# Product 2 of a graph network: two 256-column matmuls per tile pair become one of 512 columns, and the residual adds both halves of the bank

## The chip, the core and the metric

The kernel runs on one core of a Trainium2 chip. Its time is the device time of one execution in microseconds (us), as the median of several runs. A core has a matrix engine (TensorE, PE in the profile; its weight loads are PEld), a vector engine (VectorE, DVE), a scalar engine (ScalarE, ACT), GpSimd (POOL) and a queue engine (SyncE, SP). They run side by side and wait for each other through semaphores. PE writes only to PSUM, which has 8 banks of 512 float32 columns on 128 partitions.

## The reference

Four layers follow each other on x of 2048 rows and 256 features, with an adjacency matrix of 2048 by 2048:

```
x = x + gnn0(layernorm(x), adj)      # norm_adj @ relu(norm_adj @ (x W1) + b1) W12 + b12
x = x + moe0(layernorm(x))           # 16 experts, the best 2 of each row, then a layernorm
x = x + gnn1(layernorm(x), adj)      # relu((adj + I normalised) @ x @ W)
x = x + moe1(layernorm(x))           # 8 experts, the best 2 of each row
norm_adj = d^-1/2[:, None] * adj * d^-1/2[None, :]
```

The first graph layer multiplies twice by the adjacency matrix. "Product 1" is the first of the two. "Product 2" is the second: `norm_adj @ (relu(...) W12)`, 2048 x 2048 times 2048 x 256. Only product 2 is changed here. The product of the second graph layer uses the same helper, and keeps its form.

## The kernel before

**Numbers split in two.** Products with the adjacency matrix keep nearly full float32 accuracy by splitting each operand into a high part, rounded to PE's fast float32 format (fp32r), and a low part, the rest. A product is three matmuls: high by high, high by low, low by high. The features X are kept as two tiles, `Xhi` and `Xlo`, each [128, 16, 256]: 16 row tiles j of 128 rows and 256 features.

**Product 2 by units.** The adjacency matrix lies in SBUF (`AT`, 16 x 16 tiles of 128 x 128). A unit is 8 of these tiles, 1024 columns. For each unit ACT makes the high part (`a_hi`, L674), DVE makes the low part by a subtraction (`a_lo`, L1052), and PE uses both (`rows_times`, L1533). There are two buffers for each part (`Uhi`, `Ulo`), used in turn: ACT and DVE can be one to two units ahead of PE, no more. In product 2 of layer 0 there are 32 units: 4 that cover the output rows 0 and 1 (`first_rows`), then 28 for the rows n = 2 to 15, two units (h = 0, 1) a row. In this text a "row" n of the product is a row tile of 128 rows. PE's weights are the adjacency tile, the features stream past; each pair of output row m and feature tile j takes two matmuls of 256 columns with the same weights (`Xhi`, L1538, and `Xlo`, L1539) and one with the low part of the weights (L1543). All three add into the first 256 columns of the output row's bank; the other 256 columns of that bank are not used.

**What follows each row.** When PE has finished a row m, `residual` (L1072) on DVE scales it by the degrees and adds it to R (L1077), takes the statistics of the new row (L1083, L1084) and the variance (L1085). POOL raises it to the power -0.5 (`sigma`, L450), DVE makes the shift (`shift`, L1090), ACT writes the normalised row (`xn_out`, L695), PE turns it (`gate_x`, L1556) and multiplies it by the gate (`gate_y`, L1566). At n = 6, 9, 11, 13 and 15 DVE also picks the best experts of a batch of rows (`route_a`, L1093), and one row later computes their slots (`route_b`, L1119). At n = 8 and n = 11 ACT splits the first weights of the experts (L867, L872), and DVE their low parts at n = 10, 11, 13 and 14 (L1178, L1184). POOL then sends the rows to the experts (L496).

**The order of each engine is written out.** Each engine has its own program, executed in order. In row n (`rows`, L1187 for DVE, L716 for ACT, L499 for POOL, L1599 for PE):

- DVE: `a_lo` of the first unit, `residual` of row n-1, `a_lo` of the second unit, `shift` of row n-1, then routing and the weights' low parts where they are due.
- ACT: `a_hi` of both units, the gate's copy of row n-2, `xn_out` of row n-1, the exponentials of the routing, the weights' high parts.
- PE: the three kinds of matmuls of the first unit, `gate_y`, the ranks of the routing, the second unit, `gate_x` of row n-1.

An `a_hi` waits for the buffer (`hi_free`), an `a_lo` for its high part (`ahi`) and its buffer (`lo_free`). After the last row `counts` makes the table by which the experts' stage runs; SP loads the second expert's weights after the last unit (L359), and ACT fetches the first tile of sorted rows (L960).

**Where things lie.** `Xhi` and `Xlo` lie one behind the other, 16 KB a partition each. While the degrees are summed at the start (`row_sums`), two helpers use the last part of this space, which is filled last: `red` the end of `Xlo`, and `fold[0]` the end of `Xhi`.

Of the kernel before, what the change touches and what calls it, by code (L numbers as in the profile page):

```python
# [5 lines left out]
F32 = mybir.dt.float32  # L6
F32R = mybir.dt.float32r
# [3 lines left out]
ALU = mybir.AluOpType  # L11
# [4 lines left out]
P = 128  # L16
# [4 lines left out]
def moe_gnn_kernel(nc, x, adj_cols, wgcn1, bgcn1, wgcn12, bgcn12, wg0, bg0, w1_0, b1_0, w2_0, b2_0, gamma, beta,  # L21
                   wgnn, wg1, w1_1, b1_1, w2_1, b2_1, out):

    N, D = out.shape[0] - P, out.shape[1]
    KD = D // P
    NT = N // P
    WIDE = 512
    NB = N // WIDE
    UB = WIDE // P
# [27 lines left out]
    with ctx:  # L57
# [4 lines left out]
        def sb(name, shape, dt, at=None):  # L62
            size = 1
            for s in shape[1:]:
                size *= s
            size *= 2 if dt == BF16 else 4
            off = top[0] if at is None else at
            t = nc.alloc_sbuf_tensor_at(name, shape, dt, offset=off)
            end = (off + size + 63) // 64 * 64
            if at is None:  # L70
                top[0] = end
            return t, end

        def lasting(name, shape, dt):
            return sb(name, shape, dt)[0]

        R_off = base
        R = lasting("R", [P, NT, D], F32)
# [18 lines left out]
        deg, vare, dis, rstd = to_pow[:, 0:2, :], to_pow[:, 2, :], powers[:, 0:2, :], powers[:, 2, :]  # L97
# [30 lines left out]
        def in_set(name, shape, dt):  # L128
            t, cur[0] = sb(name, shape, dt, at=cur[0])
            return t  # L130
# [1 line left out]
        SLOT = N * 4  # L132
        AT = in_set("AT", [P, NT, NT, P], F32)
        wide = cur[0]
        Xhi = in_set("Xhi", [P, NT, D], F32R)
        Xlo = in_set("Xlo", [P, NT, D], F32R)
        UNIT = 1024
        ring = cur[0]
        Uhi = [in_set(f"Uhi{s}", [P, UNIT], F32R) for s in range(2)]
# [4 lines left out]

        HT = sb("HT", [P, NB, KD, WIDE], F32, at=R_off)[0]
        red = sb("red", [P, 2 * UB, P], F32, at=ring - UB * D * 4)[0]
        fold = [sb(f"fold{s}", [P, UNIT], F32, at=at)[0] for s, at in enumerate((wide + NT * D * 4 - UNIT * 4, ring + 2 * UNIT * 4))]
        xnT1 = sb("xnT1", [P, KD, WIDE], F32, at=zone - UNIT * 4)[0]
        cur[0] = ring + 2 * UNIT * 4
        ids_e = in_set("ids_e", [P, EMAX], I32)  # L150
# [49 lines left out]
        PS = ctx.enter_context(nc.psum_tensor("PS", [P, 8, BANK], F32))  # L200
# [36 lines left out]
        def o_bank(l, n):  # L237
            return n if l == 1 and n < UB else O_PS[l][n % UB]

        def rows_done(l, n):  # L240
            return ROWS[l] + max(2 * n + 2, 2 * LEAD[l])
# [3 lines left out]
        def S(name):  # L245
            if name not in names:
                names[name] = ctx.enter_context(nc.semaphore(name))
            return names[name]
# [751 lines left out]
        def _(dve):  # L1000
# [71 lines left out]
            def residual(l, n):  # L1072
                T = ORDER[l][n]
                if l == 0:
                    dve.wait_ge(S("lo_free"), rows_done(0, n))
                    dve.wait_ge(S("r_bias"), T // UB + 1)
                    dve.scalar_tensor_tensor(R[:, T, :], PS[:, o_bank(0, n), 0:D], dis[:, 0, T:T + 1], R[:, T, :],  # L1077
                                             ALU.mult, ALU.add).then_inc(S("res"), 1)
                else:
                    dve.wait_ge(S("relu3"), n + 1)  # L1080
                    dve.tensor_tensor(R[:, T, :], R[:, T, :], u_sb[:], ALU.add).then_inc(S("res"), 1)
                dve.wait_ge(S("res"), l * NT + n + 1)
                c.done(dve.bn_stats(stats[:, n % UB, :], R[:, T, :]))  # L1083
                c.done(dve.bn_aggr(mv[:, T, :], stats[:, n % UB, :]))  # L1084
                dve.tensor_scalar(vare[:, T:T + 1], mv[:, T, 1:2], LN_EPS, None, ALU.add).then_inc(S("vare"), 1)  # L1085
# [101 lines left out]
            def rows(l):  # L1187
                for n in range(LEAD[l], NT):
                    a_lo(ROWS[l] + 2 * n)
                    for m in ended(l, n):  # L1190
                        residual(l, m)
                    a_lo(ROWS[l] + 2 * n + 1)
                    if n == 5 + l:
                        dve.wait_ge(S("alo"), ROWS[l] + 2 * n)
                        dve.memset(Mcum[:, 0, :], 0.0).then_inc(S("m_zero"), 1)
                    for m in ended(l, n):
                        shift(l, m)
                    for b, at in enumerate(ROUTE_AT):
                        if n == at:
                            route_a(l, b)  # L1200
                        if n == at + 1:
                            route_b(l, b)
                    if l == 0 and n in (3, 5):
                        r_bias(2 if n == 3 else 3)
                    if n in (10, 11):
                        first_w1lo(l, n - 10)
                    if n in (13, 14):
                        first_w2lo(l, n - 13)
                residual(l, NT - 1)
                route_b(l, 4)  # L1210
                shift(l, NT - 1)
                route_a(l, 5)
                route_b(l, 5)
                counts(l)
# [233 lines left out]
        def _(pe):  # L1448
# [84 lines left out]
            def rows_times(l, n, pairs):  # L1533

                pe.wait_ge(S("ahi"), n + 1)
                for i, (m, j) in enumerate(pairs):
                    hi = Uhi[n % 2][:, i * P:(i + 1) * P]
                    pe.matmul(PS[:, o_bank(l, m), 0:D], hi, Xhi[:, j, :], start=(j == 0), stop=False)  # L1538
                    ins = pe.matmul(PS[:, o_bank(l, m), 0:D], hi, Xlo[:, j, :], start=False, stop=False)  # L1539
                ins.then_inc(S("hi_free"), 1)  # L1540
                pe.wait_ge(S("alo"), n + 1)
                for i, (m, j) in enumerate(pairs):
                    ins = pe.matmul(PS[:, o_bank(l, m), 0:D], Ulo[n % 2][:, i * P:(i + 1) * P], Xhi[:, j, :],  # L1543
                                    start=False, stop=(j == NT - 1))
                ins.then_inc(S("lo_free"), 1)

            def first_rows(q):
                pe.wait_ge(S("s2_lo"), UB * (q + 1))
                rows_times(0, U2 + q, [(m, j) for m in range(2) for j in range(q * UB, (q + 1) * UB)])
# [49 lines left out]
            def rows(l):  # L1599
                for n in range(LEAD[l], NT):  # L1600
                    if n >= UB + l:
                        pe.wait_ge(S("res"), l * NT + n - UB + 1)
                    for h in range(2):
                        rows_times(l, ROWS[l] + 2 * n + h, [(n, j) for j in range(h * NT // 2, (h + 1) * NT // 2)])
                        if h == 0:
                            for m in ended(l, n - 1):
                                gate_y(l, m)
                            for b, at in enumerate(ROUTE_AT):
                                if n == at + 1:
                                    rank(l, b)  # L1610
                    for m in ended(l, n):
                        gate_x(l, m)
                gate_y(l, NT - 2)
                rank(l, 4)
                gate_x(l, NT - 1)
                gate_y(l, NT - 1)
                rank(l, 5)
                total(l)

            def combine():  # L1620
# [23 lines left out]
                def four(u):  # L1644
                    pe.wait_ge(S("s3_lo"), 2 * u + 2)
                    rows_times(1, V0 + u, [(m, j) for m in range(UB) for j in (2 * u, 2 * u + 1)])
# [190 lines left out]
```

## Time and profile before

| | us |
|---|---|
| median of 3 runs | 1044.12 |
| lowest and highest | 1042.44 and 1047.08 |
| the profiled execution | 1044.56 |
| its span | 1042.8 |

The busy shares over the span are PE 90%, PEld 80%, DVE 60%, ACT 51% and POOL 37%. These are averages over stages with very different limits. Product 2 with what follows each row runs from about 156 us to 268 us after the span's start, a little over a tenth of it. PE matmuls overlap each other, so the duration of one is longer than the distance from its start to the next start; the second is what a matmul costs. Idle time in the rows is put down to the engine and line that released the wait.

### The profile page before, as it was taken

Reading aid. Unit: us, or ns where it says so; the run is one execution under the profiler, and the core shown is the slowest. Engines: PE = TensorE matmul, PEld = TensorE weight load, DVE = VectorE, ACT = ScalarE, POOL = GpSimd, SP = SyncE. Lnnn points to the kernel's source line nnn. Section 1 sums busy time; section 2 is a strip of 40 time slices with the busy share of each in tenths; the row PEclk is TensorE's granted clock in tenths of the full one; section 3 lists DMA queues with packets and bytes.
Section 4 is the critical chain, followed back from the end, with each engine's and each line's share of the span. In section 5 each row is a group of like instructions: output and inputs, shape, how many; then the busy total and the mean of one; then the engine's idle time right before and its main releaser. Section 6 shows DMA issues by size and latency. Waiting matters only on the chain. (4 is left out here: it accounts for less than half of the span.)

```text
span 1042.8 us, 21354 instructions
## 1 busy us (share of the span) xinstructions
PE 936.2 (90%) x6116; PEld 830.1 (80%) x6116; DVE 624.5 (60%) x1356; ACT 530.0 (51%) x951; POOL 390.2 (37%) x360
## 2 busy tenths in 40 slices
PE   7899999999679989999999476999869999999994
PEld 7457789999569878898988346899858999999993
DVE  7743556778546655666565366568836555555551
ACT  5233444445046765767565045554416656656641
POOL 3110001247524554545454322246633444344421
PEclk9899999999789999999999799999959999999997
DMA  9900010322656677666567290612274555255221
GB/s 374 377 1 1 0 62 31 102 78 89 218 185 187 189 211 240 203 192 173 133 209 222 65 413 29 217 48 79 87 241 140 145 150 151 41 148 150 41 44 29
DMA packets 82963, 148.49 MB, mean 142 GB/s; under 512 B 7696, under 2 KB 66448, under 8 KB 78736
## 3 DMA queue, kind: packets, MB, share of 16 engines
q1 hardware_dynamic: 57008, 115.42, 31.4%
q0 software_dynamic: 14016, 19.41, 10.5%
q10 hardware_dynamic: 11808, 12.10, 4.1%
q8 instruction: 60, 0.98, 0.4%
q14 instruction: 71, 0.58, 0.2%
HBM read 119.21 MB, written 27.69 MB: 141 GB/s over the span
## 5 line engine op out<-in xcount | busy, mean ns | idle before, releaser
L1753 PE MATMUL PS<-w2hi,hThi 128*128 (+1 forms) x608 | 178.3, 293 | 2.7 <-issue 2.7
L1755 PE MATMUL PS<-w2hi,hTlo 128*128 (+1 forms) x608 | 172.0, 283 | 0.0
L1754 PE MATMUL PS<-w2lo,hThi 128*128 (+1 forms) x608 | 172.0, 283 | 0.0
L1538 PE MATMUL PS<-Xhi,Uhi 128*128 128x256 f32 x512 | 131.3, 294 | 14.8 <-ACT Uhi L674 8.1
L1052 DVE TENSOR_TENSOR Ulo<-AT,Uhi 128x1024 fp32r<-128x1024 f32 x86 | 105.0, 1227 | 55.0 <-ACT Uhi L674 54.4
L1726 PE MATMUL PS<-w1hi,xThi 128*128 (+1 forms) x312 | 131.7, 422 | 5.9 <-DVE w1lo L1363 4.1
L1396 DVE TENSOR_TENSOR hrow<-PS,b_bc 128x512 f32<-128x512 f32 x152 | 102.6, 689 | 54.0 <-PE PS L1728 47.6
L572 POOL TENSOR_TENSOR w2lo<-raw,w2hi 128x1024 f32 (+1 forms) x44 | 108.1, 2516 | 64.7 <-issue 38.9
L936 ACT ACTIVATE hThi<-PS 128x512 fp32r<-128x512 f32 x152 | 84.7, 595 | 82.7 <-PE PS L1742 81.2
L1539 PE MATMUL PS<-Xlo,Uhi 128*128 128x256 f32 x512 | 126.4, 285 | 0.0
L1728 PE MATMUL PS<-w1hi,xTlo 128*128 (+1 forms) x312 | 124.5, 399 | 0.0
L1727 PE MATMUL PS<-w1lo,xThi 128*128 (+1 forms) x312 | 124.1, 398 | 0.0
L1404 DVE TENSOR_TENSOR hTlo<-PS,hThi 128x512 fp32r<-128x512 f32 x152 | 99.8, 687 | 33.7 <-ACT hThi L936 32.7
L1753 PEld LDWEIGHTS PS<-w2hi,hThi 128*128 128x128 f32 x608 | 116.3, 191 | 4.0 <-issue 4.0
L1754 PEld LDWEIGHTS PS<-w2lo,hThi 128*128 128x128 f32 x608 | 116.6, 192 | 0.0
L1755 PEld LDWEIGHTS PS<-w2hi,hTlo 128*128 128x128 f32 x608 | 116.4, 191 | 0.0
L1538 PEld LDWEIGHTS PS<-Xhi,Uhi 128*128 128x128 f32 x512 | 98.6, 193 | 18.0 <-issue 10.2
L564 POOL DMA_INDIRECT out_dram<-y_sb,idx_use x36 | 57.3, 1592 | 147.2 <-ACT y_sb L905 97.3
L564 POOL DMA_INDIRECT acc_d<-y_sb,idx_use x40 | 67.2, 1681 | 110.7 <-DVE y_sb L1379 74.4
L450 POOL TENSOR_TENSOR powers<-to_pow,half 128x1 f32<-128x1 f32 (+2 forms) x46 | 53.1, 1153 | 141.7 <-DVE to_pow L1085 93.8
L674 ACT ACTIVATE Uhi<-AT 128x1024 fp32r<-128x1024 f32 x86 | 88.9, 1049 | 24.1 <-PE PS L1500 14.0
L1539 PEld LDWEIGHTS PS<-Xlo,Uhi 128*128 128x128 f32 x512 | 98.8, 193 | 0.1
(200 smaller groups left out, 1824.3 us busy)
## 6 DMA issues: line engine op xcount, KB each, us to landing
raw<-in_L_ffn_W_dram SPq DMA_DIRECT2D x48, 1024.0 KB
AT<-in_adj_dram SPq DMA_DIRECT2D x32, 1024.0 KB, 14.4
b_bc<-in_L_ffn_b_dram SPq DMA_DIRECT2D x24, 512.0 KB, 4.7
xg<-xs_d ACTq DMA_DIRECT2D x82, 144.0 KB
R<-in_x_dram SPq DMA_DIRECT2D x8, 512.0 KB, 3.6
xs_d<-dummy SPq DMA_DIRECT2D x26, 144.0 KB, 2.8
b_bc<-in_L_ffn_b_dram SPq DMA_DIRECT2D x24, 128.0 KB, 5.8
out_dram<-R SPq DMA_DIRECT2D x16, 128.0 KB, 1.7
```

The source lines that it names most:

```text
L564: pool.indirect_dma_start(sum_d[l], bass.IndirectOffsetOnAxis(idx_use[:, odd:odd + 1], 0), y_sb[odd][:], None, bounds_check=N + P - 1, oob ...
L572: pool.tensor_tensor(w2lo[:, slot_w, 4 * q:4 * q + 4, :].rearrange("p a c d -> p (a c) d"), raw2[:, 4 * q:4 * q + 4, :], w2hi[:, slot_w, 4 ...
L1052: dve.tensor_tensor(unit_dst(Ulo[n % 2][:], n), unit_src(n), unit_dst(Uhi[n % 2][:].bitcast(F32), n), ALU.subtract).then_inc(S("alo"), 1)
L1396: dve.tensor_tensor(hrow[:, b * BANK:(b + 1) * BANK], PS[:, H_PS[b], :], bias, ALU.add).then_inc(S(f"h_biased{l}"), 1)
L1538: pe.matmul(PS[:, o_bank(l, m), 0:D], hi, Xhi[:, j, :], start=(j == 0), stop=False)
L1539: ins = pe.matmul(PS[:, o_bank(l, m), 0:D], hi, Xlo[:, j, :], start=False, stop=False)
L1726: pe.matmul(PS[:, H_PS[b], :], xThi[:, k, :], hi, start=(k == 0), stop=False)
L1727: pe.matmul(PS[:, H_PS[b], :], xThi[:, k, :], lo, start=False, stop=False)
L1728: ins = pe.matmul(PS[:, H_PS[b], :], xTlo[:, k, :], hi, start=False, stop=(k == KD - 1))
L1753: pe.matmul(yp, hThi[:, k, :], hi, start=(k == 0), stop=False)
L1754: pe.matmul(yp, hThi[:, k, :], lo, start=False, stop=False)
L1755: ins = pe.matmul(yp, hTlo[:, k, :], hi, start=False, stop=(k == HC - 1))
```

## The change

`Xhi` and `Xlo` become two halves of one tile `X` of [128, 16, 2, 256]: behind the 256 high values of a feature tile lie its 256 low values. In layer 0, `rows_times` makes one matmul of 512 columns with the weights of the high part, in place of two of 256 columns; its first half gives high by high, its second half high by low, in the two halves of the bank. The third matmul, with the low part of the weights, goes into the first half as before. `residual` then has two steps: the first half scaled and added to R, and, after a wait for it, the second half scaled and added to R. Layer 1 keeps its three matmuls, now with slices of `X`. `fold[0]` moves to the place just below `red`.

```diff
-        Xhi = in_set("Xhi", [P, NT, D], F32R)
-        Xlo = in_set("Xlo", [P, NT, D], F32R)
+        X = in_set("X", [P, NT, 2, D], F32R)
+        Xhi, Xlo = X[:, :, 0, :], X[:, :, 1, :]
...
-        fold = [sb(f"fold{s}", [P, UNIT], F32, at=at)[0] for s, at in enumerate((wide + NT * D * 4 - UNIT * 4, ring + 2 * UNIT * 4))]
+        fold = [sb(f"fold{s}", [P, UNIT], F32, at=at)[0] for s, at in enumerate((ring - UB * D * 4 - UNIT * 4, ring + 2 * UNIT * 4))]
...
                     dve.wait_ge(S("r_bias"), T // UB + 1)
                     dve.scalar_tensor_tensor(R[:, T, :], PS[:, o_bank(0, n), 0:D], dis[:, 0, T:T + 1], R[:, T, :],
+                                             ALU.mult, ALU.add).then_inc(S("res_half"), 1)
+                    dve.wait_ge(S("res_half"), n + 1)
+                    dve.scalar_tensor_tensor(R[:, T, :], PS[:, o_bank(0, n), D:2 * D], dis[:, 0, T:T + 1], R[:, T, :],
                                              ALU.mult, ALU.add).then_inc(S("res"), 1)
...
                     hi = Uhi[n % 2][:, i * P:(i + 1) * P]
-                    pe.matmul(PS[:, o_bank(l, m), 0:D], hi, Xhi[:, j, :], start=(j == 0), stop=False)
-                    ins = pe.matmul(PS[:, o_bank(l, m), 0:D], hi, Xlo[:, j, :], start=False, stop=False)
+                    if l == 0:
+                        ins = pe.matmul(PS[:, o_bank(l, m), :], hi, X[:, j, :, :].rearrange("p s d -> p (s d)"),
+                                        start=(j == 0), stop=False)
+                    else:
+                        pe.matmul(PS[:, o_bank(l, m), 0:D], hi, Xhi[:, j, :], start=(j == 0), stop=False)
+                        ins = pe.matmul(PS[:, o_bank(l, m), 0:D], hi, Xlo[:, j, :], start=False, stop=False)
```

## Rows read from the trace of the kernel before

**Rows 1.** Waits from 155 to 272 us: who waited for whom, us, times, longest.

```profile
DVE R L1077 <- PE PS L1543: 2.4, 3, 1.5
```

**Rows 2.** Windows over rows 2 to 8 and 9 to 15: busy us, clock, DMA.

```profile
171.00:217.00 46.00, 46.00 (x391) 45.68 (x389) 32.48 (x83) 22.50 (x32) 12.07 (x14) 1.00 0.23 76
217.00:268.00 51.00, 46.82 (x397) 45.90 (x396) 44.26 (x138) 22.20 (x35) 32.51 (x29) 1.00 0.24 83
```

**Rows 3.** Timeline, PE weight loads that waited at the start of rows 9 and 12.

```profile
217.41 0.18 PEld L1538 LDWEIGHTS PS<-Xhi,Uhi 128*128 128x128 f32 x1 [0.64 <-issue]
...
240.01 0.19 PEld L1538 LDWEIGHTS PS<-Xhi,Uhi 128*128 128x128 f32 x1 [2.45 <-issue]
```

**Rows 4.** Timeline, DVE over row 4: start us, us, engine, line, idle before.

```profile
183.54 1.23 DVE L1052 TENSOR_TENSOR Ulo<-AT,Uhi 128x1024 fp32r<-128x1024 f32 x1 [0.48 <-ACT Uhi L674]
184.68 0.48 DVE L1077 SCALAR_TENSOR_TENSOR R<-PS,powers,R 128x256 f32<-128x256 f32 x1
185.19 0.43 DVE L1083 BATCH_NORM_STATS2 stats<-R 128x6 f32<-128x256 f32 x1
...
185.87 0.15 DVE L1085 TENSOR_SCALAR to_pow<-mv 128x1 f32<-128x1 f32 x1
185.95 1.23 DVE L1052 TENSOR_TENSOR Ulo<-AT,Uhi 128x1024 fp32r<-128x1024 f32 x1
187.61 0.16 DVE L1090 SCALAR_TENSOR_TENSOR nshift<-mv,powers 128x1 f32<-128x1 f32 x1 [0.43 <-POOL powers L450]
189.39 1.23 DVE L1052 TENSOR_TENSOR Ulo<-AT,Uhi 128x1024 fp32r<-128x1024 f32 x1 [1.62 <-ACT Uhi L674]
```

**Rows 5.** Timeline, POOL and ACT in the same row.

```profile
186.20 1.37 POOL L450 TENSOR_TENSOR powers<-to_pow,half 128x1 f32<-128x1 f32 x1 [4.48 <-DVE to_pow L1085]
...
187.81 0.60 ACT L695 ACTIVATE xrA<-R,nshift,powers 128x256 f32<-128x256 f32 x1 [2.56 <-DVE nshift L1090]
188.31 1.04 ACT L674 ACTIVATE Uhi<-AT 128x1024 fp32r<-128x1024 f32 x1
```

**Rows 6.** Timeline, the three residuals that waited for PE.

```profile
171.68 0.48 DVE L1077 SCALAR_TENSOR_TENSOR R<-PS,powers,R 128x256 f32<-128x256 f32 x1 [1.52 <-PE PS L1543]
...
191.06 0.48 DVE L1077 SCALAR_TENSOR_TENSOR R<-PS,powers,R 128x256 f32<-128x256 f32 x1 [0.45 <-PE PS L1543]
...
197.48 0.48 DVE L1077 SCALAR_TENSOR_TENSOR R<-PS,powers,R 128x256 f32<-128x256 f32 x1 [0.45 <-PE PS L1543]
```

**Rows 7.** Timeline, PE at the end of a unit's high part in product 2.

```profile
205.57 0.28 PE L1538 MATMUL PS<-Xhi,Uhi 128*128 128x256 f32 x1
205.69 0.28 PE L1539 MATMUL PS<-Xlo,Uhi 128*128 128x256 f32 x1
205.81 1.12 PE L1543 MATMUL PS<-Xhi,Ulo 128*128 128x256 f32 x8
```

**Rows 8.** Timeline, PE in product 1, matmuls of 512 columns.

```profile
125.11 0.40 PE L1499 MATMUL PS<-Uhi,Xhi 128*128 128x512 f32 x1
125.34 0.39 PE L1500 MATMUL PS<-Uhi,Xlo 128*128 128x512 f32 x1
125.57 0.40 PE L1499 MATMUL PS<-Uhi,Xhi 128*128 128x512 f32 x1
```

**Rows 9.** Timeline, DVE and POOL behind the last residual.

```profile
268.03 0.15 DVE L1085 TENSOR_SCALAR to_pow<-mv 128x1 f32<-128x1 f32 x1
...
268.40 0.98 POOL L496 DMA_INDIRECT xs_d<-xrB,slot  x1 [0.30 <-DVE to_pow L1085]
...
270.06 0.16 DVE L1090 SCALAR_TENSOR_TENSOR nshift<-mv,powers 128x1 f32<-128x1 f32 x1 [0.44 <-POOL powers L450]
```

**Rows 10.** Timeline, PE and SP after the last `xn_out`.

```profile
270.91 0.69 PE L1556 MATMUL PS<-ident,xrB 128*128 128x128 f32 x2 [3.44 <-ACT xrB L695]
...
271.25 0.43 SPq L360 DMA_DIRECT2D b_bc<-in_L_ffn_b_dram  x1
```

**Rows 11.** Window right after PE's 3.44 us of idle time (columns as in rows 2).

```profile
270.00:272.00 2.00, 0.69 (x2) 0.29 (x2) 0.16 (x1) 0.97 (x2) 1.18 (x3) 0.51 0.29 104
```

## The prediction, made before the changed kernel ran

> **What bounds the kernel now.** I read the page first (PE busy 90% of the span), then the waits and the windows of the stretch in which product 2 runs, then the timelines of each engine in it. The page invites the thought that PE is the bound and that fewer matmuls help. The waits of the stretch say otherwise: of the 16 residuals only 3 waited for PE, 2.4 us in all [rows 1]. The windows divide the stretch. In rows 2 to 8 PE is busy 46.00 of 46.00 us and DVE 32.48; in rows 9 to 15 DVE is busy 44.26 of 51 us and PE has holes [rows 2]. PE waits at the start of row 9 (0.64 us) and of row 12 (2.45 us) [rows 3].
>
> The reader should see in the timelines why: a loop goes round once a row without PE. The low part of a row's first unit starts; the residual starts 1.14 us later, the statistics 0.51 us after it, the variance ends at 186.02; POOL raises it to a power, and the shift starts at 187.61, 1.59 us after the variance; ACT writes the normalised row at 187.81, makes the next high part from 188.31 to 189.35, and DVE starts the next low part at 189.39 [rows 4, 5]. One turn is 189.39 - 183.54 = 5.85 us. The low part of the second unit (1.23 us) lies inside the 1.59 us of POOL [rows 4]. PE needs for a plain row the distance between two residuals that PE released: 197.48 - 191.06 = 6.42 us [rows 6]. So in plain rows PE leads by 0.45 us (the two waits in rows 6), and where routing or weight splitting is added to DVE or ACT the loop is longer than PE's row. The loop's slack behind PE is thus at most half a microsecond, and none from row 7 on, where no residual waits any more.
>
> **The change part by part.**
>
> *Removed on PE: 256 matmuls and 256 weight loads.* There are 16 x 16 pairs. Two matmuls of 256 columns start 0.12 us apart, so a pair takes 0.24 us; the eight low ones follow at the same pace [rows 7]. *Added: 256 matmuls of 512 columns.* Product 1 has these, of the same type: starts 0.23 us apart [rows 8]. Saved 0.01 us a pair, with the two digits of the timeline 0.00 to 0.02; taken 0.0095. A unit has 8 pairs: 0.076 us a unit (bounds 0 and 0.16), 0.15 a row, 2.4 us over 32 units, if all of it counted (bounds 0 and 5).
>
> The Trainium skill ("TensorE: Matmul & The Clock Gate", Back-to-back issue gap) gives two rules that differ from this row. Its isolated gap, the columns at full clock and 2.5 ns, would save 2.5 ns a pair, an estimate of 0.6 us over 256 pairs. Its sustained figure of about 131 ns for 512 columns would save 109 ns a pair, an estimate of 28 us of PE time. The 0.23 us of product 1 contradicts the second, and the 0.12 us for 256 columns is wider than the first would have it; by either only PE's lead would change, not the loop that I find to be the bound.
>
> *Added on DVE: 16 scaled additions, each after a wait for the one before it.* The first half's addition is followed by the second half's like the statistics are now: an instruction of 0.48 us, a wait, and the next start 0.51 us after the first [rows 4]. Same shape, same bank, so 0.515 us each (other residuals show 0.51 and 0.52), 8.2 us in all. Nothing hides it: in each row it stands between the loop's low part and its variance. Queued behind the waiting instruction are the statistics, the second unit's low part and the shift; ACT's next high part waits for the shift, and PE for that. Bounds: without any cost of the wait an instruction of this length is followed 0.09 us before its end (the low part of 1.23 us, the residual 1.14 later [rows 4]), so 0.39; above, 0.60.
>
> The Trainium skill ("VectorE: DVE Perf Modes", The DRAIN you can't avoid) says that a semaphore between two instructions of this engine costs nothing extra. The rows do not agree: 1.14 us behind an instruction of 1.23 without a wait, 0.51 behind one of 0.48 with a wait. By the page's rule the sixteen would cost an estimate of 6.2 us and not 8.2, and the forecast would be 2 us lower.
>
> *The loop against PE, row by row.* I carry both lags, positive for later. Residual 0 waits for PE now, and PE comes 4 units x 0.076 = 0.3 us earlier: -0.3. Residuals 0 to 3 add 4 x 0.515: +1.8 before residual 4. Residual 4 waited 0.45 for PE and now comes behind it: the loop's lag there is 1.8 - 0.45, and after it 1.85. Residual 5 the same: 1.85 - 0.45 + 0.515 = 1.9. A plain turn is now 5.85 + 0.515 = 6.37, PE's row 6.42 - 0.15 = 6.27: the loop is the bound in plain rows too. From row 7 on each residual adds its 0.515 in full: residuals 6 to 15 are ten, 5.15. Sum before the end: -0.3 + 16 x 0.515 - 0.9 = +7.0.
>
> *The end of the stretch.* The last variance ends at 268.18; by the usual 1.59 us the shift would start at 269.77, but POOL is still sending rows, and it starts at 270.06 [rows 9]. Those sends start earlier in the loop, before the last residual, so 0.3 us of the last addition is covered: +6.7. Everything behind it hangs on that shift: ACT's last row, PE's turn of it, and SP's loads for the second expert, which start 0.4 us behind [rows 10]. All of it moves by the same amount, and then the experts' stage.
>
> *Moved: X interleaved, fold[0] elsewhere.* The instructions keep their number and their sizes; reads and writes stay runs of 256 values. Both places of fold[0] are filled after the degrees are known. Cost 0, bounds -0.3 and +0.3. Layer 1 unchanged: 0.
>
> **Sum.** The profiled execution of 1044.56 us becomes 1051.3. It lies 0.44 above the median of 1044.12, so against that median 1050.8; I say 1051.
>
> **The rivals.**
>
> *PE sets the pace after all.* If POOL or ACT had play in each row that I do not see, the additions would be hidden and only PE's saving would count: 1044.1 - 2.4 = 1041.7, not slower. It decides if the loop has over 0.5 us of slack a row. For it: PE is busy 46 of 46 us up to 217 [rows 2]. Against it: that busy time contains a lead of 0.45 at most, and from 217 us PE itself waits.
>
> *Only the second half pays.* Up to row 7 the additions hide behind PE, which gives 16 units x 0.076 = 1.2 us; from residual 8 on 8 x 0.515 = 4.1 are paid, less 0.3 at the end: +2.6, 1046.7. It needs plain rows to be PE-bound at 6.27 against a turn of 6.37, so a turn would have to be only 0.1 us shorter than I read, but also rows 3 and 7, where PE has no such reserve, to swallow their additions.
>
> *The clock falls in a hole.* PE's hole at row 12 grows from 2.45 us [rows 3]: the loop adds 0.515 and PE itself comes 0.15 earlier, and a wait that row 11 does not fully pass on adds to it, so 3.1 to 3.5. The one idle time of 3.44 us in the stretch is followed by a granted clock of 0.51 of full speed (1.2 in place of 2.4 GHz) [rows 10, 11], while behind 2.45 us it stayed at 1.00 [rows 2]. At half the clock a row of PE takes about 12.6 us in place of 6.3, but the clock would come back within the row or two; half a row lost is 3.2, of which row 13's routing covers about 1: +2 on top, 1053.
>
> *The wide matmul is no cheaper than two.* Then PE's lead of 0.3 is missing and nothing else: 1051.3. It is inside the forecast.
>
> **How the numbers follow.** The forecast 55%, with its own range 1049 to 1053; only the second half 22%; PE sets the pace 8%; the clock 15%. What a measurement can tell from no change is 0.5%, 5.2 us, so the border is 1049.3. Faster by more than that needs under 1038.9, which no case reaches: 3% for what I overlook. Same: PE's pace without those 3, the 22%, and some 6% of the forecast's lower side: 33%. Slower: 64%. The range reaches down to the second rival's case and up past the clock's: 1045 to 1054.5.
>
> **What would show it.** Right: L1538 has 256 matmuls of 512 columns in this stretch with starts 0.23 apart; two additions a residual, 0.51 to 0.52 apart; no residual from 2 on waits for PE; PE's weight loads wait at the start of most rows; the shift of the last row at about 276.8. Wrong: additions that wait for PE in plain rows, a last shift before 273, or a time under 1047.

## The result, and the profile after

| | before | after |
|---|---|---|
| median, us (9 runs each) | 1046.04 | 1050.90 |
| lowest to highest | 1042.44 to 1047.79 | 1049.79 to 1054.02 |
| profiled execution, its span | 1044.56, 1042.8 | 1050.77, 1049.1 |

The ratio of the times is 1.0059, with a 95% interval of 1.0044 to 1.0075: the change costs 6.2 us (4.6 to 7.8). The two medians alone differ by 4.9 us, which lies in that interval. The forecast was 1051.0, with a range of 1045 to 1054.5. The kernel with 256 fewer matmuls is the slower one.

**The waits.** The list of who waited for whom from 155 to 280 us, after. It answers to [rows 1]; the columns are total us, times, longest.

```profile
PE PS L1542 <- ACT Uhi L674: 8.7, 7, 3.1
...
DVE R L1077 <- PE PS L1550: 1.4, 1, 1.4
```

Only residual 0 still waits for PE. The two waits of 0.45 us in [rows 6] are gone, and PE now waits seven times for the high part (8.7 us in all), against three times before (3.2 us).

**The windows.** The same two stretches as in [rows 2].

```profile
171.00:217.00 46.00, 44.15 (x269) 38.65 (x268) 36.03 (x91) 18.84 (x30) 10.73 (x12) 1.00 0.22 73
217.00:268.00 51.00, 43.46 (x265) 36.99 (x264) 42.77 (x126) 22.75 (x34) 30.34 (x26) 1.00 0.22 77
```

In the first, PE no longer fills the stretch (44.15 of 46) and DVE has 3.6 us more. The granted clock stayed at 1.00 of full speed.

**The loop.** DVE over row 4, after; it answers to [rows 4].

```profile
184.37 1.23 DVE L1052 TENSOR_TENSOR Ulo<-AT,Uhi 128x1024 fp32r<-128x1024 f32 x1 [0.49 <-ACT Uhi L674]
185.51 0.48 DVE L1077 SCALAR_TENSOR_TENSOR R<-PS,powers,R 128x256 f32<-128x256 f32 x1
186.03 0.48 DVE L1080 SCALAR_TENSOR_TENSOR R<-PS,powers,R 128x256 f32<-128x256 f32 x1
186.54 0.43 DVE L1086 BATCH_NORM_STATS2 stats<-R 128x6 f32<-128x256 f32 x1
...
187.22 0.15 DVE L1088 TENSOR_SCALAR to_pow<-mv 128x1 f32<-128x1 f32 x1
187.30 1.23 DVE L1052 TENSOR_TENSOR Ulo<-AT,Uhi 128x1024 fp32r<-128x1024 f32 x1
188.96 0.16 DVE L1093 SCALAR_TENSOR_TENSOR nshift<-mv,powers 128x1 f32<-128x1 f32 x1 [0.43 <-POOL powers L450]
190.74 1.23 DVE L1052 TENSOR_TENSOR Ulo<-AT,Uhi 128x1024 fp32r<-128x1024 f32 x1 [1.62 <-ACT Uhi L674]
```

The second addition starts 0.52 us after the first and the statistics 0.51 after it; everything later keeps its distances. One turn is 190.74 - 184.37 = 6.37 us, against 5.85 before.

**PE.** The timeline at the end of a unit, after, and a weight load of row 12. They answer to [rows 7] and [rows 3].

```profile
205.81 1.07 PE L1542 MATMUL PS<-X,Uhi 128*128 128x512 f32 x4
206.72 1.11 PE L1550 MATMUL PS<-X,Ulo 128*128 128x256 f32 x8
207.68 0.52 PE L1573 MATMUL PS<-wgate,xnT 128*128 128x16 f32 x4
...
243.59 1.67 PEld L1542 LDWEIGHTS PS<-X,Uhi 128*128 128x128 f32 x8 [3.30 <-issue]
```

The view starts in the middle of a unit, so four wide matmuls of the eight are seen. They take 206.72 - 205.81 = 0.91 us, 0.228 each; the eight narrow ones take 0.12 each. A pair costs 0.228 in place of 0.24. The 3.30 us before row 12 are idle time of the weight loads; PE's matmuls idled 3.09 us there.

**The end.** DVE and POOL behind the last residual, and SP's first load behind it; they answer to [rows 9] and [rows 10].

```profile
274.14 0.15 DVE L1088 TENSOR_SCALAR to_pow<-mv 128x1 f32<-128x1 f32 x1
...
274.00 0.97 POOL L496 DMA_INDIRECT xs_d<-xrB,slot  x1 [0.30 <-issue]
275.00 0.62 POOL L450 TENSOR_TENSOR powers<-to_pow,half 128x1 f32<-128x1 f32 x1
...
275.66 0.16 DVE L1093 SCALAR_TENSOR_TENSOR nshift<-mv,powers 128x1 f32<-128x1 f32 x1
...
276.84 0.43 SPq L360 DMA_DIRECT2D b_bc<-in_L_ffn_b_dram  x1
```

The last shift starts 5.60 us later than before. The stage itself began 0.40 us earlier in this execution (the last copies of product 1, L1059, start at 155.84 and not 156.24), so product 2 with its rows takes 6.00 us longer: 119.82 in place of 113.82.

### The profile page after: what moved, and what is told of

Its sections match the earlier page's. It is cut to its first block and busy times, and to the rows that moved or that the text cites. A ratio compares the mean times of both kernels' runs of the same rounds, so it can differ in the third digit from the quotient of the medians.

```text
span 1049.1 us, 20858 instructions
## 1 busy us (share of the span) xinstructions
PE 936.1 (89%) x5860; PEld 817.0 (78%) x5860; DVE 631.7 (60%) x1372; ACT 529.1 (50%) x951; POOL 391.1 (37%) x360
## 5 line engine op out<-in xcount | busy, mean ns | idle before, releaser
L1749 PE MATMUL PS<-ident,hrow 128*128 128x128 f32 x608 | 84.3, 275 | 5.6 <-ACT hrow L925 4.7
L1749 PEld LDWEIGHTS PS<-ident,hrow 128*128 128x128 f32 x608 | 68.1, 141 | 12.0 <-ACT hrow L925 11.7
L1550 PE MATMUL PS<-X,Ulo 128*128 128x256 f32 x512 | 73.9, 288 | 3.3 <-DVE Ulo L1052 3.3
L1545 PE MATMUL PS<-X,Uhi 128*128 128x256 f32 x256 | 65.8, 295 | 10.5 <-DVE X L1260 5.4
## 6 DMA issues: line engine op xcount, KB each, us to landing
AT<-in_adj_dram SPq DMA_DIRECT2D x32, 1024.0 KB, 14.8
```

Of the source, the lines that this page charges most:

```text
L1749: ins = pe.transpose(PS[:, HT_PS[b], k * P:(k + 1) * P], hrow[:, cc * P:(cc + 1) * P], ident)
```

## The experiments

Each run from e1 on is timed in 5 rounds against the kernel before on the same chip. "Rows" is the distance from the start of the last copies of product 1 (L1059 in the kernel before) to the start of the last shift, in the one profiled execution. It is the finer measure of this stage, and blind to what comes later: e1 and e8, which are the same kernel up to row 12, agree within 0.03 us that far. The two measures can differ by some 4 us (e10: +6.29 in the rows, 2.2 us by the times), so where only the rows are given, the reading rests on one trace each.

| run | rows, us | against before | time ratio, 95% interval |
|---|---|---|---|
| before | 113.82 | | |
| after | 119.82 | +6.00 | 1.0059 (1.0044 to 1.0075) |
| e1_wide_only | 114.31 | +0.49 | 0.9993 (0.9981 to 1.0005) |
| e2_one_more_add | 120.13 | +6.31 | 1.0054 (1.0036 to 1.0071) |
| e3_layout_only | 113.75 | -0.07 | 1.0006 (0.9992 to 1.0020) |
| e4_half_early | 120.00 | +6.18 | 1.0051 (1.0030 to 1.0071) |
| e8_wide_filled | 112.99 | -0.83 | 1.0002 (0.9985 to 1.0020) |
| e7_two_more_adds | 129.68 | +15.86 | 1.0142 (1.0118 to 1.0165) |
| e5_before_ahead | 113.17 | -0.65 | 1.0007 (0.9990 to 1.0024) |
| e6_after_ahead | 116.26 | +2.44 | 1.0012 (0.9998 to 1.0027) |
| e9_before_pool_lows | 120.16 | +6.34 | 1.0092 (1.0071 to 1.0114) |
| e10_after_pool_lows | 120.11 | +6.29 | 1.0021 (1.0006 to 1.0036) |
| e11_wide_pool_lows | 116.28 | +2.46 | 1.0048 (1.0028 to 1.0068) |
| e12_before_w2_late | 111.98 | -1.84 | 0.9969 (0.9956 to 0.9982) |

### The change taken apart: e1, e2, e3

```diff
 # e1, from after
-                                             ALU.mult, ALU.add).then_inc(S("res_half"), 1)
-                    dve.wait_ge(S("res_half"), n + 1)
-                    dve.scalar_tensor_tensor(R[:, T, :], PS[:, o_bank(0, n), D:2 * D], dis[:, 0, T:T + 1], R[:, T, :],
                                              ALU.mult, ALU.add).then_inc(S("res"), 1)
 # e2, from before; zero is a column of zeros
+                                             ALU.mult, ALU.add).then_inc(S("res_half"), 1)
+                    dve.wait_ge(S("res_half"), 1 * n + 1)
+                    dve.scalar_tensor_tensor(R[:, T, :], PS[:, o_bank(0, n), 0:D], zero[:, 0:1], R[:, T, :],
                                              ALU.mult, ALU.add).then_inc(S("res"), 1)
 # e3, from before: X interleaved and fold[0] moved, as in the change
```

> The kernel after with the second half's addition left out (its output lacks the product of the high part with the low features): the wide matmul, the interleaved tile and the place of fold[0] alone. Theory (the time of the change is DVE's addition in the loop low part, residual, power, shift, normalised row, high part): nothing is left that lengthens the loop, and PE comes a little earlier where it releases residuals 0, 4 and 5; the last shift 0.9 us earlier than before, the time 0.5 to 1.5 us under the kernel before. Rival (wide matmuls or the new layout cost something themselves): time 3 to 6 us above the kernel before.

> The kernel before, its narrow matmuls and separate tiles kept, with a second addition in each residual that adds zero times the bank's first half, after the same wait. Theory: 16 x 0.515 = 8.2 us, less what slack there was (0.53 at residuals 4 and 5, 0.3 at row 8, the last one behind POOL's sends 0.5): last shift +6.4, time +5.5 to +7 us. Rival (the wide matmul or the layout is the cost, the addition is hidden): time within 1 us of the kernel before.

> The kernel before with X interleaved and fold[0] moved, matmuls and residual as before. Theory: no time, within 1 us; the high and low parts of the features keep their durations within 0.01 us each. Rival (interleaving slows the writers of X or PE's reads): visible in the durations of L662, L1043, L690 and L1064, and time 2 us or more above.

e2 puts the addition into the kernel before and gets all of the cost: rows +6.31 (expected +6.4), time 1.0054, or 5.6 us. The timeline of its last residual:

```profile
272.61 0.48 DVE L1078 SCALAR_TENSOR_TENSOR R<-PS,powers,R 128x256 f32<-128x256 f32 x1
273.12 0.48 DVE L1081 SCALAR_TENSOR_TENSOR R<-PS,small,R 128x256 f32<-128x256 f32 x1
273.64 0.43 DVE L1087 BATCH_NORM_STATS2 stats<-R 128x6 f32<-128x256 f32 x1
...
275.84 0.16 DVE L1094 SCALAR_TENSOR_TENSOR nshift<-mv,powers 128x1 f32<-128x1 f32 x1
```

e3 gives no time, and the writers of X keep their durations (L662 1053 ns, L1043 1216, L690 474, L1064 484, each as before). So the layout is free and the addition is the cost, without any help of the wide matmul. The kernel after and e2 have the same work on DVE and differ by the wide matmul and the layout: from residual 0 to residual 15 the statistics of the kernel after start 0.31 or 0.32 us earlier, counted from the stage's start, the same in every row. In the closed loop the saving on PE counts once, at the one residual that waits for PE, and not again.

e1 missed its number: I expected rows 0.9 us shorter and they are 0.49 longer. The time, 0.7 us under the kernel before, fits the expectation but isn't clear of noise. Up to row 12 the rows were as expected: the low part of row 12 starts at 239.01, 82.86 us after the stage's start, against 83.69 before. This lead of 0.83 us comes from residuals 0, 4 and 5, the three that waited for PE, and doesn't grow after them. Then PE, and the windows around it:

```profile
239.12 3.65 PE L1539 MATMUL PS<-X,Uhi 128*128 128x512 f32 x8 [2.57 <-ACT Uhi L674]
```

```profile
234.00:238.00 4.00, 2.56 (x17) 2.07 (x15) 3.32 (x16) 2.69 (x5) 3.21 (x4) 1.00 0.29 97
238.00:242.00 4.00, 2.88 (x7) 2.33 (x8) 3.14 (x7) 2.20 (x4) 3.09 (x3) 0.65 0.23 84
```

After 2.57 us of idle time the granted clock fell, and eight wide matmuls took 3.65 us; the next eight took 2.06. The third rival of the prediction is real, in this run and not in the kernel after. The traced execution was the slowest of e1's twelve (1048.62 us, median 1044.59), so how often this happens isn't known.

### Was it the clock: e8

```diff
 # from e1, in PE's rows
+                    if l == 0 and n == 12:
+                        for i in range(12):
+                            pe.transpose(PS[:, XT0_PS[1], 2 * P:3 * P], ident, ident)
```

> The wide matmul with only the first half's addition (the product of the high part with the low features is missing from the output), and 12 transposes of the identity on PE ahead of row 12, into columns that nothing reads. In the run without them PE idled about 3 us there, the granted clock fell to 0.65 in the window from 238 us, and a lead of 0.9 us over the kernel before turned into a lag of 0.5 us. Theory (the clock took the merge's gain): the clock stays at 1.00 through the rows, and the last shift comes 0.7 to 1.0 us earlier than in the kernel before, measured from the last product 1 copy. Rival (rows 12 to 15 are bound by something that the wide matmul slows): the clock stays, and the lag stays at +0.5.

```profile
235.09 1.47 PE L1609 MATMUL PS<-ident 128*128 128x128 f32 x12
```

```profile
234.00:238.00 4.00, 2.83 (x24) 2.60 (x23) 3.08 (x12) 3.56 (x6) 3.21 (x3) 1.00 0.32 107
238.00:242.00 4.00, 4.00 (x27) 3.54 (x27) 3.43 (x8) 0.90 (x2) 3.08 (x3) 1.00 0.22 78
```

The clock stayed and the rows are 0.83 us shorter than before: the merge alone is worth what was expected, in the trace. The time (1.0002, interval 0.9985 to 1.0020) is too coarse to tell 0.8 us from nothing, and by the times the transposes gained nothing over e1 (0.9993). That the clock took e1's gain rests on one trace of each.

### The dose doubled: e7

> The kernel before with two zero additions in each residual, each after a wait. Theory (each addition in the loop is paid in full once the slack is used): the first sixteen cost 6.3 us of the last shift, as measured with one; the second sixteen find no slack but the last row's: 16 x 0.515 = 8.2, so +14.0 to +14.7 in the last shift and about +14 us in time. Rival (part of the addition is hidden in every row, 0.39 us each paid): +12 or less.

Rows +15.86, time ratio 1.0142, which is 14.8 us. The second sixteen cost 9.55 in the rows, 9.2 by the times; at 0.39 us each they would have cost 6.2. Row by row they were paid in full: up to residual 11 the statistics fall 6.29 us behind those of e2, 0.52 for each of twelve additions. At residual 12 the distance grows by 1.67 at once, 1.15 more than an addition. What exceeds 8.2 thus comes there, where the granted clock was at half; the fall at 222 us cost the rows nothing:

```profile
222.00:226.00 4.00, 2.76 (x16) 2.79 (x17) 2.76 (x5) 2.31 (x4) 2.58 (x3) 0.75 0.30 104
...
250.00:254.00 4.00, 4.00 (x20) 4.00 (x20) 3.36 (x9) 0.02 (x1) 2.31 (x2) 0.50 0.10 37
```

### The second half put into DVE's waits: e4

```diff
 # from after, DVE's rows: the D:2D addition becomes low_half
+                    if l == 0 and n > 2:
+                        low_half(n - 1)
                     a_lo(ROWS[l] + 2 * n)
```

> The kernel after with the second half's addition of row n-1 put ahead of the low part of row n's first unit, still after PE has finished row n-1. Theory: where DVE waited for ACT's high part (rows 3, 4, 5, 6, 9, 12, 13, with 0.48 to 3.5 us of idle) the addition goes into the wait, seven or so of sixteen are hidden, the last shift comes 2 to 3.5 us earlier than in the kernel after, the time lies 2 to 4 us above the kernel before. Rival (the number of additions on DVE counts wherever they stand): no difference from the kernel after, 5 to 6 us above the kernel before.

No gain: rows 120.00 against 119.82. It led the kernel after by 0.86 us up to the low part of row 12 (86.81 against 87.67 from the stage's start) and gave it back in a window (242 to 246 us) with a clock of 0.57. Even the 0.86 is under the 2 I expected. The edit put a wait for PE in front of the low part: the early additions waited 1.44 and 1.65 us for PE at 184.77 and 191.04. My theory had counted DVE's idle time and not whether PE had finished by then.

### The loop opened: e5 and e6

```diff
 # ACT's rows, from before (e5) and from after (e6)
-                    a_hi(ROWS[l] + 2 * n)
+                    if l == 1 or n == LEAD[l]:
+                        a_hi(ROWS[l] + 2 * n)
...
+                    if l == 0 and n + 1 < NT:
+                        a_hi(ROWS[l] + 2 * n + 2)
                     for m in ended(l, n):
                         xn_out(l, m)
```

> The kernel before with one change of order on ACT in layer 0: the high part of the next row's first unit is made before the normalised row of n-1. That opens the loop: DVE's next low part no longer hangs on the residual through POOL and ACT. Theory: where the loop was longer than both PE's row and DVE's own work (rows 8, 11, 12) it pays: last shift 1 to 2.5 us earlier than before. Rival (DVE's work alone is the bound in these rows): no change within 0.5 us.

> The kernel after with the same change of order on ACT. Theory: with the loop open the addition is hidden behind PE in the plain rows (2 to 8), and only DVE's full rows (9 to 15) pay for it, 0.515 each: last shift 3 to 4.5 us earlier than in the kernel after, 1 to 2.5 later than in the kernel before. Rival (DVE's additions count in every row, loop or no loop): at most 1.5 us earlier than the kernel after.

e6 separates the loop from the mere number of DVE's instructions. e5 and e6 differ by the same change as the kernels before and after, but its price falls from 6.00 (119.82 - 113.82) to 3.09 (116.26 - 113.17). Half of the cost lay in the closed loop. The other half is DVE's work in its full rows, as the statistics show: those of e6 lie 0.13 us behind e5's at residual 5 and 0.73 at residual 7, then 1.55, 2.06, 2.57 and 3.10 at residuals 9 to 12. The time of e6 is within noise of the kernel before (1.0012, 0.9998 to 1.0027). e5 alone gained 0.65 in the rows, less than the 1 to 2.5 expected, and nothing in time: without the additions the loop had cost little.

### DVE relieved by POOL: e9, e10, e11

```diff
 # e9 from e5, e10 from e6, e11 from e6 without the second addition
 # DVE's rows
-                    if n in (10, 11):
+                    if l == 1 and n in (10, 11):
                         first_w1lo(l, n - 10)
-                    if n in (13, 14):
+                    if l == 1 and n in (13, 14):
                         first_w2lo(l, n - 13)
...
 # POOL's rows, after sigma; first_lows makes two subtractions of 1024 columns
+                    if l == 0 and n in (10, 14):
+                        first_lows(n == 14)
```

> The kernel before with ACT's high part made ahead, and with the low parts of the first expert's weights in layer 0 (4 instructions of 1.22 us on DVE, rows 10 to 14) moved to POOL, after its power of row 10 and of row 14, where it idled over 5 us. Theory (DVE's rows 9 to 14 were the bound, 42 us of work against 38.5 of PE): DVE falls to about 37, PE becomes the bound of product 2, its holes of 3.8 us go; last shift 2.5 to 3.5 us earlier than before, time 2 to 3.5 us under it. Rival (POOL's work delays its powers or slows DVE beside it): last shift within 1 us of the kernel before.

> The kernel after with the same two edits. Theory: with the additions DVE's rows 9 to 14 are some 40 us against PE's 37.6, so part of the additions is paid; last shift 0 to 1.5 us earlier than the kernel before, 1 to 3 later than the run without the wide matmul. Rival (with PE as the bound the merge pays and the additions are free): last shift earlier than in the run with narrow matmuls by 1 to 2 us.

> The same two edits with the wide matmul and only the first half's addition (the product of the high part with the low features is missing from the output). Theory: where PE is the bound, its saving of 0.08 to 0.09 us a unit counts: last shift 1.5 to 2.5 us earlier than in the run with narrow matmuls and 4 to 6 us earlier than in the kernel before, unless PE's clock falls in a hole. Rival (the merge saves nothing anywhere): the same as with narrow matmuls.

The theory behind these fell, and with it their use for the merge. DVE and POOL in e9, in order of start:

```profile
228.62 4.72 POOL L508 TENSOR_TENSOR w1lo<-raw,w1hi 128x1024 fp32r<-128x1024 f32 x2
...
228.67 2.35 DVE L1107 SCALAR_TENSOR_TENSOR nshift<-mv,powers 128x1 f32<-128x1 f32 x1 [0.46 <-POOL powers L450]
230.94 0.21 DVE L1142 TENSOR_TENSOR slot_f<-PS,base_e 128x64 f32<-128x64 f32 x1
231.19 2.31 DVE L1143 TENSOR_TENSOR prod<-oh,slot_f 128x128 f32<-128x128 f32 x1
```

A shift of one column, 0.16 us elsewhere, took 2.35 us, and a product of 0.29 us took 2.31: each lasted until one of POOL's two subtractions was over. The rows got 6.3 us longer and the time ratio is 1.0092. The Trainium skill ("SBUF — State Buffer", Terms) says that the two engines share a port pair that one of them holds for a whole instruction while the other blocks; the trace agrees, with these 2.35 and 2.31 us.

e10 (1.0021) is faster by the times than e9, and level with it in the one trace of each. The traces show a part of why. Up to residual 12 e10 lies 1.91 us behind e9. At POOL's second pair of subtractions e9's shift took 4.63 us, over both of them; PE then idled 3.89 us, and the granted clock was 0.59 and 0.56 in the two windows of 4 us from 262 us. In e10 the two DVE instructions there took 2.32 and 2.27 us, PE idled 1.85, and the clock stayed at 1.00. In e11 the clock fell too (0.62 from 234 to 238 us). The rest is open: e9's traced execution (1047.42) is the fastest of its six, 6 us under their median. I draw nothing on the merge from this group.

The same blocking shows the other way round in the kernel before, and the prediction overlooked it. POOL's power of one column, with DVE's low part beside it (POOL's lines, then DVE's):

```profile
206.07 1.38 POOL L450 TENSOR_TENSOR powers<-to_pow,half 128x1 f32<-128x1 f32 x1 [5.68 <-DVE to_pow L1085]
212.64 0.99 POOL L450 TENSOR_TENSOR powers<-to_pow,half 128x1 f32<-128x1 f32 x1 [5.19 <-DVE to_pow L1085]
220.71 0.70 POOL L450 TENSOR_TENSOR powers<-to_pow,half 128x1 f32<-128x1 f32 x1
...
205.82 1.22 DVE L1052 TENSOR_TENSOR Ulo<-AT,Uhi 128x1024 fp32r<-128x1024 f32 x1
...
212.00 1.23 DVE L1052 TENSOR_TENSOR Ulo<-AT,Uhi 128x1024 fp32r<-128x1024 f32 x1
...
219.75 1.23 DVE L1052 TENSOR_TENSOR Ulo<-AT,Uhi 128x1024 fp32r<-128x1024 f32 x1
```

Whatever its start, the power ends 0.40 to 0.43 us after the low part. So it does in all rows of both kernels that have a low part beside it (0.39 to 0.43 us). The powers in these rows with none beside them took 0.55 to 0.63 us. So the low part of the second unit doesn't just lie inside POOL's 1.59 us: it makes some 0.8 us of them (an estimate, 1.38 less 0.55 to 0.63). A turn of the loop might be shorter by that if this low part stood behind the shift; no run tried it.

### A version that beats both: e12

```diff
 # DVE's rows, from e5
-                    if n in (13, 14):
+                    if l == 1 and n in (13, 14):
                         first_w2lo(l, n - 13)
...
                 shift(l, NT - 1)
+                if l == 0:
+                    first_w2lo(l, 0)
+                    first_w2lo(l, 1)
```

> The kernel before with ACT's high part made ahead, and with the two low parts of the first expert's second weights moved on DVE from rows 13 and 14 to behind the last shift, where DVE waited 2.92 us for the gate. Theory (DVE's own work is what rows 13 and 14 cost): 2 x 1.14 us leave the rows, of which PE's own pace lets about 1.5 count, on top of the 0.65 of the order alone; last shift 1.5 to 2.5 us earlier than before, time about 2 us under it. Rival (PE is the bound in these rows already): last shift 0.5 to 1 us earlier, no measurable difference in time.

```profile
267.53 0.16 DVE L1093 SCALAR_TENSOR_TENSOR nshift<-mv,powers 128x1 f32<-128x1 f32 x1
267.61 2.35 DVE L1187 TENSOR_TENSOR w2lo<-raw,w2hi 128x1024 fp32r<-128x1024 f32 x2
270.37 0.19 DVE L1103 TENSOR_TENSOR Lb<-PS,bg_bc 128x32 f32<-128x32 f32 x1 [0.40 <-PE PS L1572]
```

The two subtractions fill a wait that was 2.92 us and leave 0.40 of it. Rows -1.84, of which e5's order alone gave 0.65; time 0.9969 (0.9956 to 0.9982), 3.2 us under the kernel before: the median is 1041.52. It has the narrow matmuls and one addition. Taking DVE work out of the rows pays, which is the other side of the change's cost.

## Why the prediction was right

**What bounds the kernel: right.** That DVE's low part, residual, POOL's power, the shift, ACT's row and high part form a loop which PE leads by half a microsecond at most was read from [rows 4 to 6]. e2 shows that an addition in that loop costs 6.3 us with PE's work unchanged, and e6 that it costs half when the loop is open. One part of the reading was wrong without harm to the sum: POOL's 1.59 us were taken as POOL's own, and they are set by DVE's second low part.

**The size of an addition: right.** 0.515 us forecast, 0.51 to 0.52 in the trace; the lower bound of 0.39 is excluded by e7. In e4 the same addition has a successor that doesn't wait for it, and that one starts 0.41 us after it (184.77 to 185.18). The rule of the Trainium skill ("VectorE: DVE Perf Modes", The DRAIN you can't avoid) that a semaphore costs nothing extra between two DVE instructions would have given an estimate of 2 us less; the rows don't agree with it.

**The saving on PE: right.** 0.0095 us a pair forecast, 0.012 by the row above. Residual 0 came 15.12 us after the stage's start, against 15.44: the 0.3 of the sum, and all that counted in the kernel after. e8, with three residuals that wait for PE, has 0.83 of it.

**The sum: terms too small by 0.7 us.** Forecast +6.7 for the last shift, measured +6.00 from the stage's start. The waits of residuals 4 and 5 were taken as the idle 0.45 us. But an instruction that needn't wait starts before its forerunner's end (190.53 in place of 190.61), so the slack was 0.53 each: 0.16 more. At row 8 DVE had 0.23 us of idle time before the low part, a wait I had not found; the lag grew by 0.21 there in place of 0.52 (203.40 to 204.71, then 209.59 to 211.11), 0.31 more. The last residual was covered by POOL's sends in full, 0.515 and not 0.3: no low part follows there, so the power took 0.62 to 0.63 us in both traces and not the usual 1.38, and the shift hung on the send alone. -0.32 + 8.24 - 1.06 - 0.31 - 0.515 = 6.04, beside 6.00 measured.

**From the shift to the end: right in sum, not step by step.** I had everything move by the same amount. In the two traces the lag is 5.8 us at the experts' table, 4.9 at PE's first turned tile (296.17 against 291.29), 4.6 at the start of the combining stage (590.7 against 586.1), 5.5 in layer 1's first residual (673.5 against 668.0) and 6.3 at the end. The granted clock also fell at different places: in windows of 4 us from 264 us on, the time at half the clock adds up to some 68 us before and 72 after, and single stretches differ by 3.4 us. Which part is the clock and which the loads was not tried.

**The rivals.** PE did not set the pace: out. Only the second half pays: out, residuals 2 to 5 already lagged. The clock: it did not fall in the rows of the kernel after, though PE idled 3.09 us before row 12, and it fell in e1 and e4 after 2.57, in e7 after 2.15 and after 3.16, in e11 after 1.97 and in e9 after 3.89. The prediction set the weight loads' idle time of 2.45 us beside the matmuls' 3.44; the matmuls' own before row 12 was 2.24. The mechanism was right, and its price in the rows about 1.3 us (e1 against e8) and not 2. When it strikes is open: the length of the hole alone does not say.

**The signs: one came out by half.** PE's weight loads were to wait at the start of most rows. PE waited for the high part at the start of seven rows of fourteen, and not in the plain rows 4 to 6, where its next unit was ready in time.

**Luck.** The forecast of 1051.0 stood on a median of 1044.12 from three executions, so it was a rise of 6.9 us. With nine executions the median before is 1046.04, and the rise 4.9 us by the medians, 6.2 by the ratio. That 1050.9 lies so near to 1051.0 is in part chance.

**What was not foreseen** is how close the result lies to the border of 0.5%: the interval reaches from 0.44 to 0.75%.

## What to carry to other kernels

A matmul saved is worth what the start-to-start distances say: here two of 256 columns cost 0.24 us and one of 512 costs 0.23. The weight loads that were saved ran beside the matmuls (PEld busy 45.68 of 46 us, PE 46.00) [rows 2]. Before work is moved from PE to DVE, find the loop that goes around without PE, and look for a stage's slack in the waits (3 of 16 residuals) and not in the busy share (46 of 46 us). Ask of a long instruction in that loop what ran beside it: the power of 1.38 us takes some 0.6 with no low part beside it. An instruction added in such a loop is paid once a turn, and one taken out of a full engine's rows into a real wait pays back, as e12 does.

## What the runs showed of the hardware

- DVE instructions that started beside POOL's subtractions of 1024 columns from SBUF lasted 2.35, 2.31 and once 4.63 us in place of 0.16, 0.29 and 0.16 (e9).
- POOL's power of one column took up to 1.40 us and ended 0.39 to 0.43 us after DVE's subtraction of 1024 columns; with none beside it, it took 0.55 to 0.63 us (before and after).
- The granted clock fell to 1.2 GHz after 2.57 us without a matmul in e1 and stayed at 2.4 GHz after 3.09 us in the kernel after. With twelve transposes in the hole it stayed (e8).
- A DVE addition of 0.48 us was followed 0.51 to 0.52 us after its start by an instruction that waited for it, and 0.41 us after by one that did not (e4).
